# A decoder layer with a mixture of experts on one core: zero fills one batch earlier, the experts' first loads inside the attention part, and the first tile in another order

## The chip, the cores and the metric

One core of a Trainium2 chip runs the whole kernel in one launch. The metric is the device time of that launch in microseconds. Engines are called PE (matrix multiplier, with PEld for its weight loads), DVE (vector), ACT (scalar), POOL (GpSimd) and SP (the engine that here only issues transfers and waits).

## What is computed

Eight sequences of 256 tokens of width 256 go through one layer with a layer norm behind each of three blocks. Cut to what matters:

```
x = layernorm(x + self_attention(x))              # 16 heads, causal, gated queries
x = layernorm(x + cross_attention(x, ctx, mask))  # 16 heads, keys masked
g = softmax(x @ Wr); top2_w, top2_idx = top_k(g, 2); top2_w /= sum(top2_w)
hid = relu(x @ W1[e]); y[e] = hid @ W2[e]          # 8 experts, 256 -> 1024 -> 256
x = layernorm(x + sum over the two chosen experts of top2_w * y[e])
```

## The kernel before

**Two parts with a barrier between them.** `attention` is one block of five instruction streams, one for each engine, and `experts` is a second one. A block ends when all five streams have reached its end (L257 in the trace); only then does any engine start the next. The order within a stream is the order in which the code is written, and engines meet on counters (semaphores).

**Attention** runs `iteration(i, odd)` for i = 0 to 9. In iteration i the self attention of batch i, the first half of the cross attention of batch i-1 and the end of the cross attention and the routing of batch i-2 are interleaved head by head. Iteration 9 has only the end of batch 7 in it. Beside this, ACT fetches all 16 expert matrices through one buffer, `stage`, and DVE takes the largest magnitude of each (`measure`); POOL combines these over the partitions in iteration 8 (L567), and after the last iteration DVE makes the scales from them (L1258 to L1264).

**Routing** (`route(b, step)`, L1140 and on, DVE) picks two experts for each token, counts tokens for each expert in `R.run`, and turns expert and place into a row of the DRAM table `sorted_x`. Each expert has a region of 2304 rows there. POOL scatters each batch's tokens to their rows with four indirect transfers (L573). The experts' part reads whole tiles of 256 rows, so behind each expert's last row there must be zeros: after the last iteration DVE writes `R.rest`, the first free row of each expert (L1271), and SP fills 256 rows from there for each of the 8 experts (L477 to L481), reading a row number from memory before each. SP then waits for these fills and for the residual copies (L482, L483), POOL for the scatters (L577).

**The tile tables** come last on DVE (L1273 to L1291): `R.owner`, the expert of each of 23 tiles, and `R.source`, the tile's first row in `sorted_x`.

**Experts** runs `step(j, u, i)` for 23 tiles of 256 rows; with these inputs the last used tile is number 19. Weights and activations are split in two f16 numbers, high and low. Tile j needs
- on SP: `load_w1` (L1390, 1 MB), `load_w2` (L1397, 1 MB), `load_x` (L1404, 256 KB). In step j SP issues w1 of tile j+2, then w2 of tile j+1, which waits until `low_w2` of tile j-1 has released the buffer, then x of tile j+2;
- on ACT: `high_w1` (L1525), `high_w2` (L1532), the ReLUs of the hidden layer (L1544) and the store of the result of tile j-2;
- on DVE: `evac_x` (L1619, L1621), `low_hidden` (L1628), `low_w1` (L1640), `evac_y` (L1635), and `low_w2` for tiles 18 and up;
- on POOL: `low_w2` for tiles 0 to 17, in two instructions: L1448 scales `raw` in place, L1450 subtracts the high half;
- on PE: `transpose` of tile j+1 (L1478), `hidden` of tile j (L1490), `output` of tile j-1 (L1502), 4 + 48 + 48 matmuls.

Before its first `low_w1` DVE first makes the scales of each tile (L1583 to L1588), which ACT and POOL wait for, and then the tables for the gather at the end (L1592 to L1613). When the used tiles are stored, POOL gathers each token's two results with 32 indirect transfers (L1464), and DVE and ACT do the last layer norm.

```
        load_x(0, 0)
        load_w1(0)
        load_w1(1)
        load_w2(0)
        load_x(1, 1)
```

These are SP's first five loads in `experts`; DVE's start there is `low_w1(0)`, `low_w1(1)`, `evac_x(0, 0)`, then the steps.

## Time and profile before

| | |
|---|---|
| median of 3 runs | 917.03 us (914.03 to 917.83) |
| the profiled execution | 916.61 us, span in the trace 914.9 us |
| busy share PE / DVE / ACT / POOL | 77% / 63% / 40% / 39% |
| attention part | 0 to about 597.8 us |
| experts, 23 tiles | about 597.8 to 875 us |
| gather and last layer norm | 857 to 914.9 us |
| granted PE clock, mean | 0.909 |

A busy share is an average over parts that are bound by different things; POOL is busy four tenths of the span but nearly all of the time between 620 and 817 us. The chain of work that ended last is the view to begin with: it names, for each moment at the end, what released what.

### The profile page before, as it was taken

The page shows a single profiled execution, that of the slowest core. Times are in us where ns is not written, and L with a number is a line of the kernel's source. Part 1 is how long each engine was busy: PE and PEld are TensorE (multiplying, and loading weights), DVE is VectorE, ACT ScalarE, POOL GpSimd, SP SyncE. Part 2 cuts the span into 40 slices and gives each one's busy share as a digit, 9 for nine tenths or more (in the row PEclk, how much of TensorE's full clock was granted, in tenths as well). Part 3 has the DMA queues.
Part 4 walks back from the last instruction along what each step waited for, and adds up shares of the span by engine and source line. Part 5 has one row for each costly group of instructions (what it writes and reads, how often), then busy time and mean ns, then how long its engine had stood idle before and what let it go on. Part 6 is the DMA issues. An engine that isn't in the chain of part 4 may idle for free. (4 is left out here: it accounts for less than half of the span.)

```text
span 914.9 us, 16435 instructions
## 1 busy us (share of the span) xinstructions
PE 701.0 (77%) x6308; PEld 550.1 (60%) x6308; DVE 579.6 (63%) x1201; ACT 365.2 (40%) x617; POOL 353.0 (39%) x216
## 2 busy tenths in 40 slices
PE   3275688888988888879877667119999999999920
PEld 2154566665765666657655444118888887989820
DVE  8242575777775867758767271456766665788655
ACT  1022134434344443444444414026555554555313
POOL 6011122122240142212402101118999999960472
PEclk8587899999999999999999988559999999999975
DMA  4925964587667756696551500275756677668243
GB/s 127 218 67 67 140 120 97 78 128 120 107 127 92 128 119 108 96 146 118 114 81 59 71 13 25 103 262 183 272 201 240 230 241 277 223 223 276 64 141 118
DMA packets 101733, 128.57 MB, mean 141 GB/s; under 512 B 7672, under 2 KB 90520, under 8 KB 101656
## 3 DMA queue, kind: packets, MB, share of 16 engines
q1 hardware_dynamic: 81832, 96.32, 47.1%
q10 hardware_dynamic: 16752, 22.81, 7.9%
q0 software_dynamic: 3072, 8.39, 2.9%
q8 instruction: 50, 0.82, 0.4%
q14 instruction: 27, 0.22, 0.1%
HBM read 83.31 MB, written 16.53 MB: 109 GB/s over the span
## 5 line engine op out<-in xcount | busy, mean ns | idle before, releaser
L894 ACT ACTIVATE p<-ps 128x384 f32<-128x384 f32 (+1 forms) x256 | 131.5, 543 | 88.3 <-PE ps L660 44.2
L1490 PE MATMUL ph<-xTt,w 128*128 128x256 f16 x1104 | 127.9, 277 | 0.0
L1502 PE MATMUL py<-w,hid 128*128 128x256 f16 x1104 | 124.1, 273 | 0.0
L1046 DVE TENSOR_REDUCE cross_mx<-pm 128x2 f32<-128x512 f32 x128 | 84.1, 686 | 59.2 <-PE pm L631 59.2
L1490 PEld LDWEIGHTS ph<-xTt,w 128*128 128x128 f16 x1104 | 110.0, 100 | 14.1
L1502 PEld LDWEIGHTS py<-w,hid 128*128 128x128 f16 x1104 | 108.1, 98 | 12.5
L1448 POOL TENSOR_SCALAR raw<-raw,tile_scale 128x2048 f32<-128x2048 f32 x18 | 106.7, 5930 | 20.4 <-ACT w L1532 20.4
L1049 DVE TENSOR_REDUCE self_mx<-pm 128x3 f32<-128x384 f32 x128 | 68.2, 554 | 55.1 <-PE pm L636 54.0
L1544 ACT ACTIVATE hid<-ph 128x512 f16<-128x512 f32 x92 | 54.6, 597 | 97.0 <-PE ph L1490 97.0
L1450 POOL TENSOR_TENSOR w<-raw,w 128x2048 f16<-128x2048 f32 x18 | 89.3, 4963 | 1.5
L1628 DVE SCALAR_TENSOR_TENSOR hid<-ph,hid 128x512 f16<-128x512 f32 x92 | 61.9, 688 | 40.4 <-ACT hid L1544 40.4
L573 POOL DMA_INDIRECT sorted_x<-cross_out,slot x32 | 31.6, 989 | 139.6 <-DVE slot L1184 132.3
L1640 DVE SCALAR_TENSOR_TENSOR w<-raw,tile_scale,w 128x2048 f16<-128x2048 f32 x23 | 67.5, 2933 | 25.9 <-ACT w L1525 25.8
L635 PE MATMUL pm<-self_ks,self_qs 96*128 96x128 bf16 (+1 forms) x256 | 51.7, 259 | 36.9 <-DMA self_ks<-self_kp 27.7
L529 POOL CAST self_qp<-self_qf 128x512 bf16<-128x512 f32 x7 | 4.3, 616 | 188.4 <-DVE self_qf L1027 188.4
L631 PE MATMUL pm<-cross_ks,cross_qs 99*128 99x256 bf16 x256 | 49.6, 281 | 17.6 <-DMA cross_qs<-cross_qp 11.4
L1525 ACT ACTIVATE w<-raw,tile_scale 128x2048 f16<-128x2048 f32 x23 | 45.9, 1995 | 26.5 <-DMA raw<-w 26.5
L660 PE MATMUL ps<-cross_qs,cross_ks 102*128 102x256 bf16 x256 | 47.0, 278 | 12.3 <-ACT p L894 11.8
L635 PEld LDWEIGHTS pm<-self_ks,self_qs 96*128 96x128 bf16 x256 | 25.0, 101 | 51.8 <-issue 30.9
L1532 ACT ACTIVATE w<-raw,tile_scale 128x2048 f16<-128x2048 f32 x23 | 45.9, 1996 | 18.7 <-DMA raw<-w 18.7
L1464 POOL DMA_INDIRECT yg<-sorted_y,slot x32 | 32.9, 1028 | 50.0 <-DMA sorted_y<-yt 40.6
L636 PE MATMUL pm<-tri_qk,identb 128*128 128x128 bf16 x256 | 51.5, 230 | 0.0
(258 smaller groups left out, 1255.4 us busy)
## 6 DMA issues: line engine op xcount, KB each, us to landing
raw<-w SPq DMA_DIRECT2D x46, 1024.0 KB, 6.8
stage<-w ACTq DMA_DIRECT2D x16, 1024.0 KB, 6.5
self_qs<-self_qp SPq DMA_DIRECT2D x48, 128.0 KB, 7.6
self_ks<-self_kp SPq DMA_DIRECT2D x48, 128.0 KB, 9.0
cross_ks<-cross_kp SPq DMA_DIRECT2D x48, 128.0 KB, 5.5
cross_qs<-cross_qp SPq DMA_DIRECT2D x48, 128.0 KB, 4.7
xin<-sorted_x SPq DMA_DIRECT2D x23, 256.0 KB, 5.4
sorted_y<-yt ACTq DMA_DIRECT2D x23, 256.0 KB, 6.0
```

What stands on the lines that cost most here:

```text
L635: pe.matmul(bank[:, o:o + n], q[:, t * P:(t + 1) * P], k[:, 0:n], start=True, stop=False)
L636: last = pe.matmul(bank[:, o + n - P:o + n], identb[:], tri_qk[:], start=False, stop=True)
L894: act.activation(p[:, h % (2 * FOUR), 0:n], ps[:, h % 2, 0:n], ACT.Exp).then_inc(exp_done, 1)
L1046: last = dve.tensor_reduce(T.mx[:, :, h], bank.rearrange("p (t k) -> p t k", t=TT), X, ALU.max)
L1049: last = dve.tensor_reduce(T.mx[:, :, h], bank[:, 0:3 * P].rearrange("p (t k) -> p t k", t=3), X, ALU.max)
L1448: pool.tensor_scalar(raw2[:, u], raw2[:, u], scale[:, 1, j:j + 1], None, ALU.mult).then_inc(w2_scaled, 1)
L1450: pool.tensor_tensor(w2[:, j % 3, 1].rearrange("p k n -> p (k n)"), raw2[:, u], w2[:, j % 3, 0].rearrange("p k n -> p (k n)"), ALU.subtrac ...
L1490: last = pe.matmul(o, w1[:, u, a, k, f * P:(f + 1) * P], xT[:, u, b, k], start=(n == k == 0), stop=(n == len(PRODUCTS) - 1 and k == KT - 1))
L1502: last = pe.matmul(py[:, u, t * D:(t + 1) * D], hid[:, u, a, f, t * P:(t + 1) * P], w2[:, j % 3, b, f], start=(f == n == 0), stop=(f == FT ...
L1544: act.activation(hid[:, u, 0, 2 * f:2 * f + 2], ph[:, f].rearrange("p (f t) -> p f t", f=2), ACT.Relu)\
L1628: dve.scalar_tensor_tensor(hid[:, u, 1, 2 * f:2 * f + 2], ph[:, f].rearrange("p (f t) -> p f t", f=2), 0.0, hid[:, u, 0, 2 * f:2 * f + 2], ...
L1640: dve.scalar_tensor_tensor(w1[:, j % 2, 1].rearrange("p k n -> p (k n)"), raw1[:, j % 2], scale[:, 0, j:j + 1], w1[:, j % 2, 0].rearrange( ...
```

## The change

1. **Zero fills.** DVE writes `R.rest` at the end of the routing of batch 6 rather than 7, SP issues the eight fills at the end of iteration 8, each of 512 rows rather than 256 (one more batch can add up to 256 rows), and POOL waits for them (`room_cleared`) ahead of the scatter of batch 7.
2. **Buffers.** `raw1` and `xin`, the experts' buffers for w1 and x, become `Router` buffers that live through both parts; attention uses the same memory as `stage`, `raw` and its two `src` tiles.
3. **Loads inside attention.** After the last iteration SP loads w1 of tiles 0 and 1 when `R.owner` is there, then waits for `R.source` and for all scatters and loads x of tiles 0 and 1. In `experts` SP begins with `load_w2(0)`.
4. **DVE at the seam.** The scales of the matrices go to the start of iteration 9, `R.owner` is written ahead of `R.source`, the gate weights of batch 7 (`route(B - 1, 5)`) go behind the tables, and the scales of each tile are made before the barrier.
5. **First tile.** ACT and DVE treat w1 of tile 0 in two halves; `low_w1(1)` goes behind `evac_x(1)`. The tables for the gather go to the ends of steps 2 to 5.
6. **Filler matmuls.** 80 on PE after the last iteration, and 8 of f32 before the first transpose of `experts`.

```diff
@@ attention, SP
+            if i == B:
+                sp.wait_ge(rest_ready, 1)
+                for e in range(E):
+                    row = sp.value_load(R.rest[0:1, e:e + 1], min_val=0, max_val=E * ROOM - TILE - S)
+                    sp.dma_start(R.xs_d[bass.ds(row, TILE + S)].rearrange("(n p) d -> p n d", p=P),
+                                 R.zeros[:].unsqueeze(1).to_broadcast((P, (TILE + S) // P, D))).then_inc(room_cleared, 16)
         schedule(iteration)
-        sp.wait_ge(rest_ready, 1)
-        for e in range(E):
-            row = sp.value_load(R.rest[0:1, e:e + 1], min_val=0, max_val=E * ROOM - TILE)
-            sp.dma_start(R.xs_d[bass.ds(row, TILE)].rearrange("(n p) d -> p n d", p=P),
-                         R.zeros[:].unsqueeze(1).to_broadcast((P, TILE // P, D))).then_inc(mask_written, 16)
+        sp.wait_ge(owner_ready, 1)
+        sp.wait_ge(largest_ready, 2 * E)
+        sp.wait_ge(placed, 5)
+        for j in range(2):
+            expert = sp.value_load(R.owner[0:1, j:j + 1], min_val=0, max_val=E - 1)
+            sp.dma_start(R.raw1[:, j].rearrange("p (k n) -> p k n", k=KT),
+                         w_1[bass.ds(expert, 1)].rearrange("o (k p) n -> p (o k) n", p=P))\
+              .then_inc(R.w1_in[j], 16)
+        sp.wait_ge(source_ready, 1)
+        sp.wait_ge(scattered, 16 * TOP * TT * B)
+        for j in range(2):
+            row = sp.value_load(R.source[0:1, j:j + 1], min_val=0, max_val=E * ROOM)
+            sp.dma_start(R.xin[:, j], R.xs_d[bass.ds(row, TILE)].rearrange("(t p) d -> p t d", p=P))\
+              .then_inc(R.x_in[j], 16)
         sp.wait_ge(x2_written, 16 * B)
...
@@ attention, POOL
+                if i - 2 == B - 1:
+                    pool.wait_ge(room_cleared, 16 * E)
                 for k in range(TOP):
...
-        pool.wait_ge(scattered, 16 * TOP * TT * B)
@@ attention, PE
         schedule(iteration)
+        pe.wait_ge(max_read, C.through(B - 1))
+        fill(pm[:, 0, 0:P], FILL_END)
@@ attention, DVE
+            if step == 4 and b == B - 2:
+                dve.tensor_tensor(R.rest[:], R.run[:], R.room[:], ALU.add).then_inc(rest_ready, 1)
+            if step == 5:
...
         def iteration(i, odd):
+            if i == B + 1:
+                scales()
...
         setup.link(dve.tensor_reduce(owner_f[:], passed[:], X, ALU.add))
+        dve.tensor_scalar(R.owner[:], owner_f[:], float(E - 1), None, ALU.min).then_inc(owner_ready, 1)
...
@@ experts, SP
-        load_x(0, 0)
-        load_w1(0)
-        load_w1(1)
         load_w2(0)
-        load_x(1, 1)
@@ experts, PE
+        for _ in range(FILL_START):
+            pe.matmul(ph[:, 3, 0:P], identf[:], identf[:], start=True, stop=True)
@@ experts, ACT
-        act.wait_ge(scale_ready, 1)
-        high_w1(0)
+        for k in range(KT):
+            wait(act, w1_in[0], 16)
+            act.activation(w1[:, 0, 0, k], raw1[:, 0, k * F:(k + 1) * F], ACT.Identity, scale=scale[:, 0, 0:1])\
+               .then_inc(w1_high, 1)
         high_w1(1)
         high_w2(0)
@@ experts, DVE
-        low_w1(0)
-        low_w1(1)
+        for k in range(KT):
+            dve.wait_ge(w1_high, k + 1)
+            last = dve.scalar_tensor_tensor(w1[:, 0, 1, k], raw1[:, 0, k * F:(k + 1) * F], scale[:, 0, 0:1],
+                                            w1[:, 0, 0, k], ALU.mult, ALU.subtract)
+        last.then_inc(w1_low, 1)
         evac_x(0, 0)
         def step(j, u, i):
             if not (j == NTILE - 1):
                 evac_x(j + 1, 1 - u)
+            if j == 0:
+                low_w1(1)
             low_hidden(j, u)
             if j + 2 < NTILE:
                 low_w1(j + 2)
+            if j in (2, 3, 4, 5):
+                (slots, used_tiles, gates, factors)[j - 2]()
```

**SP at the seam, before** (line, operation, out<-in, shape, waits; TENSOR_LOAD reads a row or expert number). Here the fills stand behind the last residual copy (L471); of eight alike the last is shown.

```order
L471 DMA x<-cross_out 128x512 [waits cross_ln_done]
L479 TENSOR_LOAD rest [waits rest_ready]
...
L480 DMA sorted_x<-zeros 128x2x256
L257 UNCONDITIONAL_BRANCH [waits mask_written,x2_written]
L1387 UNCONDITIONAL_BRANCH [waits barrier_Pool_Activation_PE_DVE_SP_release]
...
L1408 DMA xin<-sorted_x 128x2x256
...
L1392 DMA raw<-w 128x2x1024
```

**SP at the seam, after the change.**

```order
L493 DMA sorted_x<-zeros 128x4x256
L485 DMA x<-cross_out 128x512 [waits cross_ln_done]
L503 TENSOR_LOAD owner [waits placed,largest_ready,owner_ready]
...
L504 DMA raw<-w 128x2x1024
...
L510 TENSOR_LOAD source [waits scattered,source_ready]
...
L511 DMA xin<-sorted_x 128x2x256
L268 UNCONDITIONAL_BRANCH [waits mask_written,x2_written]
L1430 UNCONDITIONAL_BRANCH [waits barrier_Pool_Activation_PE_DVE_SP_release]
...
L1443 DMA raw<-w 128x8x256
```

The fills (twice the columns) have moved ahead of the last residual copy, and two w1 loads and two x loads stand ahead of the barrier, with w2 of tile 0 the first load behind it.

**DVE at the start of `experts`, before** (the rows on tables stand between L1588 and L1640). `tile_scale` is what ACT and POOL wait for.

```order
L1588 TENSOR_REDUCE tile_scale<-owned_scale 128x23 [waits dve_chain2]
...
L1640 SCALAR_TENSOR_TENSOR w<-raw,tile_scale,w 128x2048 [waits w1_high,dve_chain2]
L1640 SCALAR_TENSOR_TENSOR w<-raw,tile_scale,w 128x2048 [waits w1_high]
L1619 TENSOR_SCALAR xTt<-pt 128x512 [waits t_done]
L1621 SCALAR_TENSOR_TENSOR xTt<-pt,xTt 128x512 [waits x_high]
L1619 TENSOR_SCALAR xTt<-pt 128x512 [waits t_done]
L1621 SCALAR_TENSOR_TENSOR xTt<-pt,xTt 128x512 [waits x_high]
L1628 SCALAR_TENSOR_TENSOR hid<-ph,hid 128x512 [waits relu_done] x4
```

**DVE at the start of `experts`, after the change.**

```order
L1618 UNCONDITIONAL_BRANCH [waits barrier_Pool_Activation_PE_DVE_SP_release]
L1689 SCALAR_TENSOR_TENSOR w<-raw,tile_scale,w 128x1024 [waits w1_high] x2
L1655 TENSOR_SCALAR xTt<-pt 128x512 [waits t_done]
L1657 SCALAR_TENSOR_TENSOR xTt<-pt,xTt 128x512 [waits x_high]
L1655 TENSOR_SCALAR xTt<-pt 128x512 [waits t_done]
L1657 SCALAR_TENSOR_TENSOR xTt<-pt,xTt 128x512 [waits x_high]
L1676 SCALAR_TENSOR_TENSOR w<-raw,tile_scale,w 128x2048 [waits w1_high]
L1664 SCALAR_TENSOR_TENSOR hid<-ph,hid 128x512 [waits relu_done] x4
L1676 SCALAR_TENSOR_TENSOR w<-raw,tile_scale,w 128x2048 [waits w1_high]
```

Nothing is left on DVE between the barrier and the first `low_w1`, which is in two halves, and the `low_w1` of tile 1 has moved behind both `evac_x`.

## Rows read from the trace of the kernel before

**Rows 1.** Chain that ended last: start us, us, what

```profile
743.91 5.63 POOL w L1450
...
751.42 7.64 DMA xin<-sorted_x
...
857.08 2.89 POOL yg L1464
```

**Rows 2.** Timeline, attention's end: start us, us, engine line op out<-in xcount [idle <-releaser]

```profile
551.98 0.17 DVE L1184 CAST slot<-slot_f 128x4 int32<-128x4 f32 x1
574.80 0.73 DVE L1130 TENSOR_SCALAR cross_out<-cross_an,cross_mv,cross_rstd 128x256 f32<-128x256 f32 x2
583.68 0.17 DVE L1184 CAST slot<-slot_f 128x4 int32<-128x4 f32 x1
586.59 9.03 SPq L480 DMA_DIRECT2D sorted_x<-zeros  x8
586.81 0.34 DVE L1281 TENSOR_REDUCE owner_f<-passed 128x23 f32<-128x184 f32 x1
587.92 0.96 POOL L573 DMA_INDIRECT sorted_x<-cross_out,slot  x1 [0.30 <-issue]
597.90 0.35 DVE L1583 TENSOR_TENSOR owned<-owner_f,expert_no 128x184 f32<-128x184 f32 x1 [8.49 <-PEq L257]
```

**Rows 3.** Timeline, first tile of the experts

```profile
599.79 1.53 SPq L1392 DMA_DIRECT2D raw<-w  x2
605.91 2.00 ACT L1525 ACTIVATE w<-raw,tile_scale 128x2048 f16<-128x2048 f32 x1 [25.99 <-DMA raw<-w]
612.75 0.68 DVE L1619 TENSOR_SCALAR xTt<-pt 128x512 f16<-128x512 f32 x1
613.62 5.46 POOL L1448 TENSOR_SCALAR raw<-raw,tile_scale 128x2048 f32<-128x2048 f32 x1 [14.79 <-ACT w L1532]
614.31 1.09 PE L1478 MATMUL pt<-ident,xin 128*128 128x128 f32 x4 [11.75 <-DVE xTt L1621]
615.19 7.52 PE L1490 MATMUL ph<-xTt,w 128*128 128x256 f16 x48
625.26 2.35 DVE L1640 SCALAR_TENSOR_TENSOR w<-raw,tile_scale,w 128x2048 f16<-128x2048 f32 x1 [1.20 <-ACT w L1525]
```

**Rows 4.** Timeline, POOL and DVE in the later tiles

```profile
627.22 5.70 POOL L1448 TENSOR_SCALAR raw<-raw,tile_scale 128x2048 f32<-128x2048 f32 x1 [3.98 <-ACT w L1532]
...
631.25 2.34 DVE L1640 SCALAR_TENSOR_TENSOR w<-raw,tile_scale,w 128x2048 f16<-128x2048 f32 x1
...
653.64 4.08 POOL L1450 TENSOR_TENSOR w<-raw,w 128x2048 f16<-128x2048 f32 x1
...
654.10 5.77 DVE L1640 SCALAR_TENSOR_TENSOR w<-raw,tile_scale,w 128x2048 f16<-128x2048 f32 x1 [1.20 <-ACT w L1525]
...
657.71 7.47 POOL L1448 TENSOR_SCALAR raw<-raw,tile_scale 128x2048 f32<-128x2048 f32 x1
...
812.42 4.08 POOL L1450 TENSOR_TENSOR w<-raw,w 128x2048 f16<-128x2048 f32 x1
```

**Rows 5.** Timeline, PE in the experts' part

```profile
815.85 5.40 PE L1490 MATMUL ph<-xTt,w 128*128 128x256 f16 x48
...
826.76 5.40 PE L1490 MATMUL ph<-xTt,w 128*128 128x256 f16 x48
```

**Rows 6.** Waits of PE, 612 to 880 us: total us, times, longest

```profile
PE pt L1478 <- DMA xin<-sorted_x: 4.1, 4, 2.3
```

**Rows 7.** Busy time by stretch: PE, PEld, DVE, ACT, POOL, PE clock, DMA share, GB/s

```profile
40.00:41.00 1.00, 0.90 (x7) 0.47 (x4) 0.50 (x2) 0.00 (x0) 0.00 (x0) 0.50 1.10 390
590.00:597.00 7.00, 0.00 (x0) 0.00 (x0) 0.00 (x0) 0.00 (x0) 0.00 (x0) 0.50 0.66 235
```

**Rows 8.** DMA issues, with KB each and us to landing: 580 to 625, then 611.0 to 611.8

```profile
sorted_x<-cross_out,slot POOLq DMA_INDIRECT x4, 2.6
...
raw<-w SPq DMA_DIRECT2D x1, 1024.0 KB, 5.0
```

138 lines of the change are left out of this document (73 added, 65 removed).

## The prediction

> **What bounds the kernel now.** I read the chain of waits first. It ends in the gather, 32 indirect transfers on POOL that begin at 857.08 us when the used tiles are stored [rows 1]; behind them nothing changes, so the end moves with the last used tiles. Ahead of them the chain runs over POOL's `low_w2`, then over a load of x, then over PE: at 743.91 + 5.63 = 749.5 us POOL releases a buffer, SP issues w2 and behind it x at 751.42, that takes 7.64 us, and the next thing in the chain is the transpose that waited for it [rows 1]. SP's queue thus ties PE to POOL: x of a tile comes up to 9.5 us behind the end of `low_w2` two tiles back. PE waited for x four times, 4.1 us in all [rows 6]. So there are two clocks in the experts' part. PE needs 826.76 - 815.85 = 10.91 us a tile when nothing holds it [rows 5]. POOL's `low_w2` of tiles 1 to 17 runs from 627.22 to 812.42 + 4.08 = 816.5 us [rows 4], 189.3 us or 11.13 a tile: POOL is the slower. PE's hidden layer of tile 19 begins at 826.76, 10.3 us behind POOL's end: little slack is left over the 9.5 and the transpose. What the change is worth is how much earlier **both** start; the smaller of the two gains is nearly what the end gets.
>
> Then the timeline at the seam. Batch 7's slot numbers are ready at 583.85, the last scatter leaves POOL at 588.9, but the eight fills run 586.59 to 595.62 on SP [rows 2], 1.13 us each, paced by SP since the DMA engines are busy only 0.66 [rows 7]. The next part starts at about 597.8, DVE's first instruction of it at 597.90. There PE's first matmul of the hidden layer begins at 615.19 and POOL at 613.62 [rows 3]: 17.4 and 15.8 us in which PE has eight transposes, and all wait for w1 and w2 (ACT until 605.91 [rows 3]) and then for ACT and DVE to split them. The granted clock at the seam is 0.50, the 1.2 GHz level [rows 7].
>
> **The change, part by part.**
>
> *Fills one batch early.* They start at 552.15, behind `slot` of batch 6 [rows 2]. They are 8 x 512 KB, 4.2 MB. The rate lies between the 235 GB/s of the fills now and the 390 GB/s of a saturated stretch early in the kernel, in which a fill of 1.8 MB ran too [rows 7]: 18 to 11 us, so they end between 563 and 572 us. Attention's own transfers there are a scatter and a residual copy. The first to need anything of it is the layer norm of batch 7 at 574.80, which waits for the scatter of batch 6, then the scatter of batch 7 at 584.1 (`room_cleared`). Cost nothing, covered by 3 to 12 us; if the cover is gone, each us over is a us on the end. DVE's one more instruction, `rest`, is as short as its neighbours (0.17 us) and stands behind `slot`, so nobody waits for it but SP.
>
> *Start of the experts' part.* Between `slot` and the table chain seven or eight short DVE instructions leave (gate steps, scales, `rest`), some 1.1 us: `owner_f`, now there at 587.15 [rows 2], comes at 586.0 and `owner` 0.2 later. SP issues two w1 loads at the pace of its fills, 1.13 us each, until 588.5, and waits for the scatters. Now these land 2.6 us after issue [rows 8]; the last leaves at 587.92 + 0.96 = 588.9, so 591.5. Behind 2 MB of w1 loads it may take up to the 5.0 us of a 1 MB load [rows 8], 593.9. I take 592.3. Two x loads, 2.3 us, and the barrier 0.2: the part starts at 594.8, **3.0 us earlier** (1.4 to 3.8). PE's 80 filler matmuls end before that: DVE has read batch 7's counts before 583.68 [rows 2], and 128 columns at 1.2 GHz are 0.107 us, so 80 of them last 8.5 us, to 592. DVE, whose last instruction before the barrier was ready to leave 8.49 us before 597.90 [rows 2] and which now has some eight more to do, ends near 591.
>
> *First tile, PE.* All from the start of the part. ACT's halves of w1 take 1.0 us each (2.00 for the whole, [rows 3]), DVE's 1.2 (2.35 for the whole): `low_w1(0)` ends at 3.8. PE waits for its identity on POOL, 1.2, then 8 fillers and 4 transposes at 0.27 each (1.09 for four [rows 3]), 3.3: the first `evac_x` starts at 4.5. Now it is 2.44 us from there to the first hidden matmul (612.75 to 615.19, [rows 3]), so PE begins at **7.0 instead of 17.4: 10.4 us**, 13.4 with the earlier start.
>
> *First tile, POOL.* w2(0) is issued at 0.8 and lands 5.0 us later as a load with nothing ahead of it [rows 8]; the bound is the 6.1 us that the first w1 load took (599.79 to 605.91, [rows 3]). ACT has finished both w1 by 4.4, so w2's high half runs 5.8 to 7.8; POOL's L1448 7.9 to 13.4 (5.46), L1450 to 17.5 (4.08). The second `low_w2` waits for ACT and for DVE. `low_w1(2)`, which ACT's high half of w1(2) released at 625.26, 10.1 us behind the first hidden matmul [rows 3], is due at 17.1, just ahead of the end of L1450; ACT goes on with w2(1) for 1.9 us more, to 19.0.
>
> Here the rows show a lock. DVE's `low_w1` takes 5.77 us at 654.10 for 2.35 of work, until POOL's L1450 has ended; POOL's L1448 then takes 7.47 at 657.71 instead of the 5.46 of the first [rows 3, 4]. But the one at 631.25 takes 2.34 inside POOL's L1448 [rows 4]: that instruction holds nobody off. So `low_w1(2)` runs 17.4 to 19.8 and the second `low_w2` begins at **19.8 instead of 29.4: 9.6 us**, 12.6 with the earlier start. With the load at 6.1 us L1450 ends at 18.6 and that is 20.9: 8.5.
>
> The Trainium skill (SBUF — State Buffer, Who interferes with whom) says that a DVE instruction with two SBUF inputs and a GpSimd instruction that reads SBUF exclude each other for their whole length, whichever comes second. The trace agrees for L1450 and for L1448 behind DVE, not for DVE behind L1448. By the rule in full `low_w1(1)` at 8.7 would wait for the whole L1448, to 13.4, the second `low_w2` would begin near 22, and the total gain would be about 10.4: 906.6 us, inside the forecast's own range below.
>
> *Tables in steps 2 to 5.* Now they cost nothing (they run in the wait for w1). Moved, they are 3 to 5 DVE instructions in each of four steps, an estimated 1 to 1.5 us a step at the 0.17 to 0.35 us of their kind [rows 2] and more for the four of 256 columns; DVE is busy 63% of the span, so it has room. Six of them have two SBUF inputs: each may wait for L1450, up to 4.08 us, and hold POOL for at most 0.4. That can make DVE late by a few us in four steps. On POOL: 0 to 2 us; I take 0.4.
>
> *Sum.* POOL's clock 12.6 - 0.4 = **12.2 us**; PE's 13.4 doesn't bind. Against the profiled execution, 916.6 - 12.2 = 904.4; the median of the runs is 0.4 above it, so 904.8.
>
> **The rivals.**
>
> *POOL loses more of it (21%).* For: in the first tiles DVE and POOL now meet where before POOL had not begun; the last scatter sits behind 2 MB of loads. Against: one `low_w1` a tile can cost at most 2 us, and did at most tiles before. Start 1.4 us earlier, the second `low_w2` 6.6 to 8.5 earlier, 0.4 to 2 for tables: a gain of 6 to 9.5, 907.5 to 911; say **909**.
>
> *PE's clock counts (12%).* PE waited 4.1 us for x in all [rows 6]. If the loads land in time for POOL's faster tiles, and the fillers bring the first hidden layer from 7.52 us to the 5.40 of later ones [rows 3, 5], the gain is PE's 13.4 plus up to 2: **902**, at best 900.5.
>
> *No change (8%).* The start moves, but SP's queue meets POOL later and the first tiles give it back, or scatters and x loads push the barrier to 597.8 again: a gain under 4.6 us, about **914**. Against: the time at the first tile goes because loads have landed, not because of order.
>
> *Slower (3%).* The fills are twice as large and run beside the scatter of batch 6, on which batch 7's layer norm waits. If 4.2 MB hold this up to T, the cross attention's end slips by T - 575. To be slower than before it must exceed the 12.2 us gain, T over 587, a rate under 4.2 MB / 35 us = 120 GB/s, half of the slowest fills seen. At 100 GB/s: 594, **924** with what else goes late.
>
> **How the numbers follow.** 56% for the forecast, 903 to 907; with the rivals' 21, 12, 8 and 3. The range 900.5 to 911.5 takes in the first two and leaves out some 11%. Half a percent, 4.6 us, is about what a measurement of this kernel can tell from no change: faster than 912.4 are the forecast and the first two rivals, 0.89; same 0.08; slower 0.03.
>
> **What would show it.** Fills between 552 and 572 us and none at the seam; batch 7's layer norm still at 574.8; the experts' part starting near 595; the first hidden matmul 7 us later, POOL's second `low_w2` 20 us later; then 11.1 us a tile on POOL and the gather at about 845. Wrong if the barrier stays at 597, if w2(0) lands over 7 us after its issue, or if POOL needs more than 11.4 us a tile.

## The result and the profile after

| | before | after the change |
|---|---|---|
| median (lowest to highest), 20 runs each | 916.62 us (908.43 to 926.75) | 908.42 us (904.68 to 919.87) |
| span of the profiled execution | 914.9 us | 906.0 us |
| busy share PE / DVE / ACT / POOL | 77 / 63 / 40 / 39% | 79 / 67 / 40 / 39% |
| granted PE clock, mean | 0.909 | 0.917 |

The ratio after to before is **0.9934, with a 95% interval of 0.9909 to 0.996**: faster by 6.1 us, with 3.7 to 8.3 us as the interval's ends. It compares the fast runs alone and isn't the quotient of the two medians, which lie 8.2 us apart. The forecast was 12.2 us. The kernel is faster, by half of what was forecast, or two thirds of it by the medians.

**How the traces are compared.** The attention part differs by some us from execution to execution of any kernel: in the two profiled ones the slot numbers of batch 7 are written at 583.68 [rows 2] and at 580.46. Of these 3.2 us 3.1 are there already at those of batch 6 (551.98 [rows 2] and 548.86, next fence), before the first of the early fills. So I count from these slot numbers, in five pieces: to POOL's first instruction of `experts` (a memset, 0.3 us behind the start of that part), from there to the first matmul of the hidden layer of tile 0, and then to the hidden layers of tiles 3, 8 and 21. From tile 21's to the end of the span it is 66.3 us before and 66.2 after, so nothing is lost behind it.

| from batch 7's slot numbers, us | before | after | gained |
|---|---|---|---|
| to POOL's memset | 14.50 | 13.69 | 0.81 |
| to the hidden layer of tile 0 | 17.01 | 7.44 | 9.57 |
| to that of tile 3 | 30.95 | 32.73 | -1.78 |
| to that of tile 8 | 55.83 | 62.53 | **-6.70** |
| to that of tile 21 | 146.63 | 142.94 | 3.69 |
| sum | 264.92 | 259.33 | 5.59 |

The sum, 5.6 us, is close to the 6.1 us of the ratio. The gain is largest at the first matmul (10.4 us), and 8.5 us of it go again by tile 8.

The timeline of the kernel after, attention's end and the seam (start us, us, engine line op out<-in xcount [idle <-releaser]):

```profile
548.86 0.17 DVE L1218 CAST slot<-slot_f 128x4 int32<-128x4 f32 x1
550.16 12.79 SPq L493 DMA_DIRECT2D sorted_x<-zeros  x8
571.56 0.74 DVE L1164 TENSOR_SCALAR cross_out<-cross_an,cross_mv,cross_rstd 128x256 f32<-128x256 f32 x2
580.46 0.17 DVE L1218 CAST slot<-slot_f 128x4 int32<-128x4 f32 x1
583.44 1.58 SPq L504 DMA_DIRECT2D raw<-w  x2
584.70 1.01 POOL L606 DMA_INDIRECT sorted_x<-cross_out,slot  x1 [0.30 <-issue]
591.79 1.52 SPq L511 DMA_DIRECT2D xin<-sorted_x  x2
594.15 0.20 POOL L1476 MEMSET ident<- 128x128 f32 x1 [8.45 <-POOLq L268]
594.57 0.38 SPq L1443 DMA_DIRECT2D raw<-w  x1
```

From `slot` of batch 6 to the layer norm of batch 7 it is 571.56 - 548.86 = 22.70 us, and it was 574.80 - 551.98 = 22.82 [rows 2]: the fills, now at 550.16, delay nothing. The last scatter leaves POOL at 585.71, but SP issues its first load of x, for which it waits for the scatters, only at 591.79, 6.1 us later. Two w1 loads stand just ahead (583.44).

The same view, the first tile:

```profile
595.03 2.48 DVE L1689 SCALAR_TENSOR_TENSOR w<-raw,tile_scale,w 128x1024 f16<-128x1024 f32 x2 [8.12 <-ACT w L1594]
600.56 2.00 ACT L1571 ACTIVATE w<-raw,tile_scale 128x2048 f16<-128x2048 f32 x1 [2.63 <-DMA raw<-w]
601.59 5.40 PE L1529 MATMUL ph<-xTt,w 128*128 128x256 f16 x48
603.12 2.34 DVE L1676 SCALAR_TENSOR_TENSOR w<-raw,tile_scale,w 128x2048 f16<-128x2048 f32 x1
604.39 6.41 POOL L1484 TENSOR_SCALAR raw<-raw,tile_scale 128x2048 f32<-128x2048 f32 x1 [9.59 <-issue]
610.88 4.95 POOL L1486 TENSOR_TENSOR w<-raw,w 128x2048 f16<-128x2048 f32 x1
615.81 5.44 POOL L1484 TENSOR_SCALAR raw<-raw,tile_scale 128x2048 f32<-128x2048 f32 x1
```

These answer to [rows 3]: the hidden layer at 601.59 (was 615.19) and at once in 5.40 us (was 7.52), `low_w1(1)` behind the first `evac_x`, and POOL's second `low_w2` at 615.81 (was 627.22).

The same view, tiles 3 to 6, all engines and ACT's queue (ACTq). This is where the time goes:

```profile
649.59 4.82 DVE L1635 TENSOR_SCALAR stores<-stores_f 128x2 int32<-128x2 f32 x1
654.53 0.68 DVE L1671 COPY yt<-py 128x512 f32<-128x512 f32 x1
658.55 5.43 POOL L1484 TENSOR_SCALAR raw<-raw,tile_scale 128x2048 f32<-128x2048 f32 x1
658.85 5.55 DVE L1676 SCALAR_TENSOR_TENSOR w<-raw,tile_scale,w 128x2048 f16<-128x2048 f32 x1
664.06 4.26 POOL L1486 TENSOR_TENSOR w<-raw,w 128x2048 f16<-128x2048 f32 x1
664.32 4.04 DVE L1639 TENSOR_TENSOR gs<-wk 128x16 f32<-128x16 f32 x1
669.11 0.69 DVE L1671 COPY yt<-py 128x512 f32<-128x512 f32 x1
669.83 0.37 ACTq L1576 DMA_DIRECT2D sorted_y<-yt  x1
670.30 2.00 ACT L1571 ACTIVATE w<-raw,tile_scale 128x2048 f16<-128x2048 f32 x1 [5.09 <-DVE yt L1671]
671.26 1.09 PE L1517 MATMUL pt<-ident,xin 128*128 128x128 f32 x4 [3.34 <-DVE xTt L1657]
672.14 6.52 PE L1529 MATMUL ph<-xTt,w 128*128 128x256 f16 x48
672.40 5.44 POOL L1484 TENSOR_SCALAR raw<-raw,tile_scale 128x2048 f32<-128x2048 f32 x1 [4.07 <-ACT w L1571]
```

Read it upwards. POOL waits 4.07 us for ACT's high half of w2 (L1571). ACT stood idle for 5.09 us because the store of a result is ahead of L1571 in its queue, and the store waits for `evac_y` (L1671) on DVE. DVE was late with that because the tables that the change put ahead of `evac_y` ran into POOL's instructions: `gs` (L1639), 16 columns wide, took 4.04 us, until POOL's L1486 had ended at 668.32. The `low_w1` ahead of it took 5.55 for 2.35 of work. A step earlier an instruction of two columns (L1635) took 4.82 us.

PE is held by the same lateness on a shorter way. Behind `evac_y` on DVE's queue stands the next `evac_x`, and PE waited 3.34 us for it before the transposes at 671.26. Its waits for `evac_x` in tiles 3 to 8 are 0.80, 3.34 and 1.44 us, and it never waits for POOL there. Behind the longest of them the granted clock is 0.83 (670 to 680), and the hidden layer takes 6.52 us instead of 5.40. From hidden layer to hidden layer tiles 3 to 8 take 10.92, 12.04, 14.86, 13.80 and 10.91 us.

POOL's wait matters for what follows. POOL and DVE both go on from the late `evac_y`, so the next `low_w1` (673.43) starts 1.03 us behind POOL's L1484 and waits again.

The waits of POOL and PE, 612 to 880 us (total us, times, longest), after:

```profile
POOL raw L1484 <- ACT w L1571: 9.3, 3, 4.3
PE pt L1517 <- DVE xTt L1657: 5.6, 3, 3.3
PE pt L1517 <- DMA xin<-sorted_x: 1.8, 2, 1.6
```

PE's waits for x have fallen from 4.1 us [rows 6] to 1.8; waits for `evac_x` are in their place. The later part and the gather, timeline:

```profile
804.32 5.63 POOL L1486 TENSOR_TENSOR w<-raw,w 128x2048 f16<-128x2048 f32 x1
848.25 2.92 POOL L1500 DMA_INDIRECT yg<-sorted_y,slot  x1 [38.29 <-DMA sorted_y<-yt]
```

POOL's last `low_w2` ends at 809.95. From the second on that is 194.1 us for 17, 11.42 a tile, against 11.13 before. The prediction had set 11.4 as the value over which it would be wrong. Counted from the slot numbers, POOL's last `low_w2` ends only 3.3 us sooner than before (232.8 and 229.5 us), while the hidden layer of tile 21 begins 5.6 us sooner: in the later tiles POOL's pace is not what sets the end. The gather starts at 848.25, not at 845.

### The profile page after: what moved, and what is told of

It reads as the page before. It is cut to its first block and busy times, and to the rows that moved or that the text cites. A ratio compares the mean times of both kernels' runs of the same rounds, so it can differ in the third digit from the quotient of the medians.

```text
span 906.0 us, 16628 instructions
## 1 busy us (share of the span) xinstructions
PE 712.1 (79%) x6404; PEld 559.8 (62%) x6404; DVE 607.5 (67%) x1202; ACT 366.2 (40%) x618; POOL 351.7 (39%) x216
## 5 line engine op out<-in xcount | busy, mean ns | idle before, releaser
L1529 PE MATMUL ph<-xTt,w 128*128 128x256 f16 x1104 | 125.4, 274 | 0.0
L1484 POOL TENSOR_SCALAR raw<-raw,tile_scale 128x2048 f32<-128x2048 f32 x18 | 110.7, 6151 | 18.9 <-issue 9.6
L1583 ACT ACTIVATE hid<-ph 128x512 f16<-128x512 f32 x92 | 54.8, 597 | 87.5 <-PE ph L1529 87.5
L1676 DVE SCALAR_TENSOR_TENSOR w<-raw,tile_scale,w 128x2048 f16<-128x2048 f32 x22 | 78.7, 3578 | 15.4 <-ACT w L1564 15.4
L1486 POOL TENSOR_TENSOR w<-raw,w 128x2048 f16<-128x2048 f32 x18 | 84.3, 4685 | 1.5
L1664 DVE SCALAR_TENSOR_TENSOR hid<-ph,hid 128x512 f16<-128x512 f32 x92 | 60.0, 686 | 20.6 <-ACT hid L1583 20.5
L1571 ACT ACTIVATE w<-raw,tile_scale 128x2048 f16<-128x2048 f32 x23 | 46.0, 1998 | 31.4 <-DMA raw<-w 19.7
L696 PE MATMUL ps<-self_qs,self_ks 99*128 99x256 bf16 (+1 forms) x256 | 50.5, 256 | 3.0 <-ACT p L928 2.7
```

The costliest lines, as they stand in the source:

```text
L1484: pool.tensor_scalar(raw2[:, u], raw2[:, u], scale[:, 1, j:j + 1], None, ALU.mult).then_inc(w2_scaled, 1)
L1486: pool.tensor_tensor(w2[:, j % 3, 1].rearrange("p k n -> p (k n)"), raw2[:, u], w2[:, j % 3, 0].rearrange("p k n -> p (k n)"), ALU.subtrac ...
L1529: last = pe.matmul(o, w1[:, u, a, k, f * P:(f + 1) * P], xT[:, u, b, k], start=(n == k == 0), stop=(n == len(PRODUCTS) - 1 and k == KT - 1))
L1571: act.activation(w2[:, j % 3, 0].rearrange("p k n -> p (k n)"), raw2[:, j % 2], ACT.Identity, scale=scale[:, 1, j:j + 1]).then_inc(w2_high, 1)
L1664: dve.scalar_tensor_tensor(hid[:, u, 1, 2 * f:2 * f + 2], ph[:, f].rearrange("p (f t) -> p f t", f=2), 0.0, hid[:, u, 0, 2 * f:2 * f + 2], ...
L1676: dve.scalar_tensor_tensor(w1[:, j % 2, 1].rearrange("p k n -> p (k n)"), raw1[:, j % 2], scale[:, 0, j:j + 1], w1[:, j % 2, 0].rearrange( ...
```

## The experiments

The theory after this reading (**order and lock**): the seam gives back little because 2 MB of loads stand ahead of the scatters, and 6 to 7 us are lost in tiles 3 to 8 because the tables stand ahead of `evac_y`. The rival ones: it is DVE's load, whatever the kind of instruction; or the loss has nothing to do with the tables. All ratios are to the kernel before, run beside on the same chip. The medians come from several chips, on which the kernel before had 915.2 to 917.8 us, so kernels are compared by their ratios. The pieces come from one profiled execution each and have no interval.

| kernel | median us (lowest to highest) | ratio, 95% interval | slot to memset | to tile 0 | to 3 | to 8 | to 21 | sum |
|---|---|---|---|---|---|---|---|---|
| before | 916.62 | | 14.50 | 17.01 | 30.95 | 55.83 | 146.63 | 264.92 |
| the change | 908.42 | 0.9934 [0.9909, 0.996] | 13.69 | 7.44 | 32.73 | 62.53 | 142.94 | 259.33 |
| e1_tables_early | 901.97 (896.99 to 909.07) | 0.9855 [0.9809, 0.9901] | 14.00 | 6.70 | 33.16 | 56.07 | 145.07 | 255.00 |
| e2_tables_start | 907.49 (902.71 to 916.9) | 0.9896 [0.9855, 0.9937] | 13.66 | 8.76 | 31.15 | 55.57 | 145.69 | 254.83 |
| e3_one_input | 902.93 (900.89 to 906.74) | 0.9868 [0.982, 0.9915] | 14.07 | 7.15 | 32.82 | 54.78 | 145.84 | 254.66 |
| e4_two_inputs | 902.36 (900.74 to 904.45) | 0.9856 [0.9811, 0.9901] | 14.00 | 7.28 | 32.94 | 56.67 | 145.43 | 256.32 |
| e5_y_first | 904.69 (901.49 to 911.66) | 0.9851 [0.9806, 0.9896] | 14.07 | 6.79 | 32.85 | 55.39 | 145.87 | 254.97 |
| f1_fills_only | 911.51 (908.24 to 917.76) | 0.9955 [0.9922, 0.9987] | 10.06 | 17.84 | 30.58 | 56.94 | 144.16 | 259.58 |
| f2_w1_last | 912.63 (905.87 to 919.21) | 0.9949 [0.9913, 0.9986] | 12.24 | 9.18 | 33.85 | 60.92 | 143.79 | 259.98 |
| f3_no_filler | 912.68 (908.12 to 922.29) | 0.9928 [0.9899, 0.9958] | 13.67 | 5.71 | 35.98 | 60.94 | 143.04 | 259.34 |
| g1_pool_6 | 902.15 (893.46 to 905.18) | 0.9808 [0.9765, 0.9851] | 14.31 | 7.90 | 36.13 | 56.25 | 141.92 | 256.51 |
| g2_one_w1 | 904.23 (898.43 to 920.9) | 0.9853 [0.9802, 0.9904] | 13.83 | 6.67 | 34.94 | 56.42 | 146.57 | 258.43 |
| g3_both | 902.0 (896.71 to 904.12) | 0.9811 [0.9774, 0.9849] | 13.88 | 7.90 | 34.10 | 56.46 | 141.92 | 254.26 |
| g4_pool_1 | 898.88 (894.23 to 903.98) | 0.9822 [0.9784, 0.986] | 14.35 | 7.89 | 33.76 | 54.58 | 141.92 | 252.50 |

The pieces are those of the table above.

### e1_tables_early: the tables ahead of the barrier

```diff
         route(B - 1, 5)
+        setup.link(dve.scalar_tensor_tensor(t_at, over(R.first[:].unsqueeze(1), (P, NT, E)), float(TILE),
+                                            R.place[:], ALU.mult, ALU.add))
+        setup.link(dve.tensor_tensor(tpw, R.pick[:], over(t_at.unsqueeze(1), (P, TOP, NT, E)), ALU.mult))
+        setup.link(dve.tensor_reduce(t_slot_f, tpw, X, ALU.add))
...
-            if j in (2, 3, 4, 5):
-                (slots, used_tiles, gates, factors)[j - 2]()
```

The instructions of `slots`, `used_tiles`, `gates` and `factors` follow the gate weights of batch 7 on DVE in attention; their temporaries lie in a buffer that attention no longer uses.

> The changed kernel with the gather's tables (15 DVE instructions) ahead of the barrier instead of in steps 2 to 5. The stretch from the first hidden matmul of tile 3 to that of tile 8 is 55.8 us before and 62.5 us in the changed kernel. Theory A (the tables in steps 2 to 5 lose it): 54.6 to 56.5 us here, and a total 5 to 7 us below the changed kernel, ratio to before 0.985 to 0.988. Theory B (the stretch is slow because POOL and the x loads now stand in another phase to PE, whatever DVE does besides): 61 us or more again, ratio as the changed kernel's 0.993. DVE had 6.9 idle us ahead of the barrier and the tables take 4.3, so neither expects a later barrier.

Measured: 0.9855 [0.9809, 0.9901], and 56.07 us from tile 3 to tile 8 instead of 62.53. Waits of POOL and PE, 600 to 840 us: none of POOL for ACT is left, PE waits for x again.

```profile
POOL raw L1503 <- issue: 8.7, 1, 8.7
PE pt L1534 <- DMA xin<-sorted_x: 7.3, 7, 2.0
```

The seam is not longer for it (14.00 us, 13.69 in the changed kernel): DVE has room there, since all wait for the scatters. So **the tables' place cost 4.3 us** by the pieces (259.33 - 255.00). The ratios' centres differ by 0.0079, 7 us, with intervals that lie just apart.

### e2_tables_start: the tables at the start of experts, where they were before

```diff
+        for table in (slots, used_tiles, gates, factors):
+            table()
         for k in range(KT):
             dve.wait_ge(w1_high, k + 1)
...
-            if j in (2, 3, 4, 5):
-                (slots, used_tiles, gates, factors)[j - 2]()
```

> The changed kernel with the tables in their old place, ahead of the first low_w1 in the experts' part. Theory A: 3 to 8 in 54.6 to 56.5 us, but the first hidden matmul about 2.5 to 3.5 us later than in the changed kernel (DVE has 4.2 us of tables, PE's fillers and first transpose cover some), ratio to before 0.988 to 0.991. Theory B: 61 us or more and the later start, ratio 0.995 or more.

Measured: the first matmul comes 8.76 us behind the memset, 1.3 later than in the changed kernel, and yet tile 3 comes no later (8.76 + 31.15 = 39.9, 7.44 + 32.73 = 40.2). The expectation was 2.5 to 3.5 later. In the changed kernel PE waits 1.88 us for POOL's first `low_w2` and 2.7 us for x in the first three tiles, in e2 none for POOL and 0.7 for x: the later start takes the place of these waits. By the pieces it is as good as e1 (254.83). Its ratio, 0.9896 [0.9855, 0.9937], does not tell it from e1, nor clearly from the changed kernel.

### e3_one_input and e4_two_inputs: dummy instructions in the tables' old steps

Both are e1 with three additional DVE instructions of 256 columns at the ends of steps 2 to 5, whose result nobody reads; they are work that is not part of the layer.

```diff
+            if j in (2, 3, 4, 5):
+                for _ in range(3):
+                    c.link(dve.tensor_reduce(dslot[:], dpw[:, 0], X, ALU.add))
```

for e3, and for e4

```diff
+                    c.link(dve.tensor_tensor(dpw[:, 1], R.pick[:], dpw[:, 0], ALU.mult))
```

> Kernel e1_tables_early with three DVE reductions of 256 columns (one SBUF input each, 0.42 us, each waiting for the last) in each of steps 2 to 5, as much work as the tables. The two forms of theory A part here. A-lock (an instruction with two SBUF inputs stands until POOL's L1486 ends): a reduction waits for nothing, 3 to 8 in at most 57 us, ratio as e1. A-load (DVE has no room for 1.3 us more a step): 3 to 8 in 60 us or more. Theory B expects 61 us.

> Kernel e1_tables_early with three DVE multiplications of 256 columns (two SBUF inputs each, 0.42 us) in each of steps 2 to 5. A-lock: single instructions of 4 us where 0.42 is the work, 3 to 8 in 60 to 63 us, ratio as the changed kernel's 0.993. A-load: the same as e3_one_input, with instructions of 0.42 us. Theory B expects 61 us, as in all four.

Measured, timeline of e3:

```profile
645.63 7.49 POOL L1505 TENSOR_SCALAR raw<-raw,tile_scale 128x2048 f32<-128x2048 f32 x1
647.73 1.31 DVE L1697 TENSOR_REDUCE dslot<-dpw 128x32 f32<-128x256 f32 x3
```

and of e4:

```profile
628.56 5.75 DVE L1668 SCALAR_TENSOR_TENSOR w<-raw,tile_scale,w 128x2048 f16<-128x2048 f32 x1 [1.20 <-ACT w L1583]
632.14 7.73 POOL L1505 TENSOR_SCALAR raw<-raw,tile_scale 128x2048 f32<-128x2048 f32 x1
634.24 4.64 DVE L1697 TENSOR_TENSOR dpw<-pick,dpw 128x256 f32<-128x256 f32 x3
...
643.24 2.95 DVE L1668 SCALAR_TENSOR_TENSOR w<-raw,tile_scale,w 128x2048 f16<-128x2048 f32 x1
```

The kind decides: three reductions take 1.31 us inside POOL's L1505, three multiplications with two inputs 4.64 us at the same place, 3.3 us more. But the total hardly moves: 54.8 and 56.7 us from tile 3 to tile 8, where the theory expected 60 or more for e4. **That was wrong.** The last row says why: `low_w1` took 5.9 to 6.0 us in e3's steps (its wait for POOL's second instruction) and takes 2.95 here, since it comes later in POOL's cycle. One wait took most of the place of another. A lock wait in itself is not the loss, and two in one step ahead of `evac_y` are not either: in the first of these steps `low_w1` (5.75 us at 628.56) and the multiplications (4.64 us) both waited, and the next tiles kept their pace (10.91 and 11.12 us). What sets the tables of the changed kernel apart is not isolated. Two things in its rows are absent here: an instruction that POOL's L1484 holds to its very end (L1635), and table instructions that meet POOL's L1486 from its start on (`gs` at 664.32, `pw` at 678.17, 4.04 and 4.29 us).

### e5_y_first: the tables behind evac_y

```diff
             if j + 2 < NTILE:
                 low_w1(j + 2)
-            if j in (2, 3, 4, 5):
-                (slots, used_tiles, gates, factors)[j - 2]()
...
                 evac_y(j - 1, 1 - u, i - 1 + u)
+            if j in (2, 3, 4, 5):
+                (slots, used_tiles, gates, factors)[j - 2]()
```

> The changed kernel with the table groups of steps 2 to 5 behind evac_y instead of ahead of it; nothing else. In the changed kernel POOL waited 9.3 us in all for ACT's high_w2, and ACT for DVE's yt (5.09 us once). Theory: the tables cost because evac_y stands behind them, ACT's store waits for evac_y, and high_w2 stands behind the store. Then POOL's waits for high_w2 fall under 3 us, the first hidden matmuls of tiles 3 and 8 lie at most 58 us apart (62.5 in the changed kernel), ratio to before 0.985 to 0.989. Rival: DVE's lateness itself holds PE (evac_x and low_hidden of the next tile are late just the same): 60 us or more, ratio 0.992 to 0.994.

Measured: the same tables in the same steps, and 0.9851 [0.9806, 0.9896]; tile 3 to tile 8 takes 55.39 us (62.53 in the changed kernel). Timeline:

```profile
654.75 7.49 POOL L1484 TENSOR_SCALAR raw<-raw,tile_scale 128x2048 f32<-128x2048 f32 x1
656.85 0.68 DVE L1671 COPY yt<-py 128x512 f32<-128x512 f32 x1
657.45 3.09 DVE L1631 TENSOR_TENSOR used<-tile_no,behind 128x23 f32<-128x23 f32 x1
660.97 1.28 DVE L1635 TENSOR_SCALAR stores<-stores_f 128x2 int32<-128x2 f32 x1
661.22 2.00 ACT L1571 ACTIVATE w<-raw,tile_scale 128x2048 f16<-128x2048 f32 x1
```

The lock waits are still there (3.09 us for an instruction of 23 columns), but `evac_y` is ahead of them, so ACT's L1571 starts at 661.22, while POOL is still in the instruction before. POOL's waits from 600 to 860 us name ACT nowhere, and PE's wait for `evac_x` is 1.8 us in all, 1.6 of it in the first tile. This shows that **the loss was the order of the four tables and `evac_y`**, and neither DVE's load nor the lock alone. The edit moves two lines, and its interval lies wholly under the changed kernel's. By which of two ways the late `evac_y` costs the time is not shown: through ACT's queue and POOL, or through the `evac_x` behind it to PE. This run takes away both waits at once, and a kernel whose store stands behind `high_w2` on ACT, which would part them, was not run.

### f1_fills_only: the kernel before with the early fills alone

```diff
+            if i == B:
+                sp.wait_ge(rest_ready, 1)
+                for e in range(E):
...
-        sp.wait_ge(rest_ready, 1)
-        for e in range(E):
...
-        sp.wait_ge(mask_written, 16 * (3 + E))
+        sp.wait_ge(mask_written, 16 * 3)
```

It goes with `rest` in the routing of batch 6 and POOL's wait for the fills ahead of batch 7's scatters, as in the change.

> The kernel before with part 1 of the change alone: the fills one batch early and of 512 rows, all else as before. SP's 9.0 us of fills leave the seam; the barrier then waits for POOL's scatters, that land 2.6 us after the last issue. From batch 7's slot to the first instruction of POOL in the experts' part it is 14.5 us before; 8 to 9 expected here, the first tile unchanged (17 us from there to the first hidden matmul), a gain of 5.5 to 6.5 us, ratio 0.993 to 0.994. If the fills delay the scatter of batch 6, layer norm 7 slips and the ratio is 0.997 or more. In the changed kernel this stretch is 13.7 us, so nearly all that the early fills give is spent there on loads.

Measured: 0.9955 [0.9922, 0.9987], and the seam falls from 14.50 to 10.06 us (8 to 9 had been expected). **By the pieces this one edit gives 5.3 us, nearly all that the whole change gives (5.6).** By the ratio it is 4.1 us (1.2 to 7.1), less than the 0.993 to 0.994 expected and not told apart from the change's 6.1. Timeline:

```profile
588.09 0.97 POOL L579 DMA_INDIRECT sorted_x<-cross_out,slot  x1 [0.30 <-issue]
593.91 0.20 POOL L1444 MEMSET ident<- 128x128 f32 x1 [4.85 <-POOLq L257]
```

From the end of the last scatter's issue to the next part it is 4.85 us. In f2 (next) SP sees the scatters landed after at most 2.3 us. What the other 2.6 us or more are is not seen in a trace; the prediction had 0.2 for a barrier.

### f2_w1_last: the two w1 loads behind the two x loads

```diff
-        for j in range(2):
-            expert = sp.value_load(R.owner[0:1, j:j + 1], min_val=0, max_val=E - 1)
...
         sp.wait_ge(source_ready, 1)
         sp.wait_ge(scattered, 16 * TOP * TT * B)
...
+        for j in range(2):
+            expert = sp.value_load(R.owner[0:1, j:j + 1], min_val=0, max_val=E - 1)
...
```

> The changed kernel with the two w1 loads behind the x loads at the end of attention. In it the scatters landed 5.3 us after the last left POOL, against 2.6 before. If w1's 2 MB ahead of them is the cause, SP issues the first x load 2.6 to 3.0 us after the last scatter left POOL, and the barrier stays within 0.7 us of where it was (w1's issues, 2.3 us, now follow). If the time is the completion wait of the indirect transfers itself, the first x load still comes over 5 us after. In both, w1 lands 4 to 6 us later, so the first hidden matmul is 3 to 5 us later: ratio 0.996 to 0.998.

Timeline of SP's queue and POOL:

```profile
582.12 1.00 POOL L606 DMA_INDIRECT sorted_x<-cross_out,slot  x1 [0.30 <-issue]
585.39 1.59 SPq L506 DMA_DIRECT2D xin<-sorted_x  x2
587.76 1.52 SPq L510 DMA_DIRECT2D raw<-w  x2
590.12 0.20 POOL L1476 MEMSET ident<- 128x128 f32 x1 [7.00 <-POOLq L268]
```

The first x load is issued 2.3 us behind the last scatter, against 6.1 with 2 MB of w1 ahead: **the early w1 loads hold the scatters up by 3.8 us.** The part starts 1.5 us sooner, but w1 is missing then and the first matmul stands 1.7 us further behind that start, 0.3 us later in all where 3 to 5 had been expected: no net gain (259.98). The ratio, 0.9949 [0.9913, 0.9986], is not told from the changed kernel's.

### f3_no_filler: without the filler matmuls

```diff
-FILL_END = 80
-FILL_START = 8
+FILL_END = 0
+FILL_START = 0
```

> The changed kernel without the 80 and the 8 filler matmuls. The clock at the first hidden layer falls from the 2.4 to the 1.2 GHz level and this takes 7.5 us instead of 5.4. If POOL's chain sets the end, the total is unchanged within 1.5 us of the changed kernel (ratio 0.992 to 0.995), since POOL's first low_w2 does not wait for PE. If PE's chain does, 2 us more: 0.9955 or more.

Measured: 0.9928 [0.9899, 0.9958], no difference from the changed kernel. Busy time by stretch of f3 (PE, PEld, DVE, ACT, POOL, PE clock, DMA share, GB/s), in which the first hidden layer stands at 609.43:

```profile
600.00:610.00 10.00, 2.56 (x11) 2.01 (x12) 4.09 (x5) 4.08 (x3) 0.50 (x2) 0.50 0.73 206
```

and of the changed kernel, with the first hidden layer at 601.59:

```profile
600.00:610.00 10.00, 7.77 (x69) 6.82 (x70) 7.52 (x10) 6.77 (x7) 5.61 (x1) 1.00 0.88 314
```

In this execution of the changed kernel the first hidden layer runs at the full 2.4 GHz; without the fillers the clock is at 0.50, 1.2 GHz, until behind the start of that layer, which takes 6.83 us instead of 5.40. The fillers don't bring this every time: e2, f2, g1, g3 and g4 have the same ones, and there that layer took 7.92, 7.47, 6.39, 6.59 and 6.36 us. And PE then waits for POOL's first `low_w2` in either case, and starts 1.7 us sooner without the eight fillers ahead of its first transpose (5.71 against 7.44). The sum is the same (259.34): PE isn't what ends last there.

### g1 to g4: towards a better kernel

All start from e1. g1 has the low half of w2 on DVE from tile 6 on, g4 from tile 1 on (`POOL_TILES = 1`); g2 loads w1 of tile 1 behind x instead of ahead of the scatters' wait; g3 is g1 and g2 together.

```diff
-POOL_TILES = 18
+POOL_TILES = 6
...
-        for j in range(2):
+        for j in (0,):
             expert = sp.value_load(R.owner[0:1, j:j + 1], min_val=0, max_val=E - 1)
...
+        for j in (1,):
+            expert = sp.value_load(R.owner[0:1, j:j + 1], min_val=0, max_val=E - 1)
...
```

> The tables ahead of the barrier (as in e1), and the low half of w2 on DVE from tile 6 on instead of tile 18. Theory: from tile 6 on POOL is idle, no instruction of DVE waits for a lock, and the loads of w2 and x are no longer tied to POOL's 9.5 to 11 us. DVE's work a tile is what it is at tiles 18 to 21 now, 26.7 us busy in 30 us at 10.92 us a tile, so PE sets the pace: from the hidden layer of tile 8 to that of tile 19 120.1 us (11 x 10.92) where the tables-early kernel took 123.2. Median 899, about 3 us under that kernel. Rival A: DVE, at 89 percent in order, becomes the bound: 11.3 us or more a tile, 124 us or more, no gain. Rival B: PE goes on waiting for x for another reason (SP's queue holds x behind w2 whichever engine frees it): 122 to 123 us and 901 to 902.

> The tables ahead of the barrier (as in e1), and of the two early w1 loads only that of tile 0 ahead of the scatters' wait; that of tile 1 goes behind the two x loads. Theory: the last scatter of attention lands late because 2 MB of w1 stand ahead of it; with 1 MB it lands 1 to 2 us sooner, so the barrier comes 12.5 to 13 us after the slot numbers of batch 7 (13.7 in the changed kernel, 12.2 with both loads behind), and the first hidden matmul still 6.7 to 7.4 us behind POOL's first memset, since w1 of tile 0 is there. POOL's first instruction on w2 waits for w2 of tile 0, not for w1 of tile 1. Median 901, a gain of 1 us that the intervals may not tell from none. Rival: ACT's high half of w1 of tile 1 stands ahead of that of w2 of tile 0 in its queue and comes late: POOL's first end on w2 slips by 1 us or more and the gain is nil, 902 to 903.

> Both: tables ahead of the barrier, one w1 load ahead of the scatters' wait, low half of w2 on DVE from tile 6 on. If the two gains are separate (one at the seam, one in the later tiles) they add: 898. If the later tiles are set by PE from there on, an earlier start is kept whole to the end; if they are set by loads, the time stays at that of the kernel with POOL up to tile 5, 899 to 900.

> The tables ahead of the barrier (as in e1), and only the low half of w2 of tile 0 on POOL; DVE does all others. Theory: with POOL out from the second tile on there is no lock and no 9.5 to 11 us instruction pair in any tile, so the hidden layers follow at PE's 10.92 us from the second on: from tile 3 to tile 8 54.6 us (56.1 in the tables-early kernel, 56.3 with POOL up to tile 5) and from tile 8 to tile 19 120.1 us. The time is 897 to 900, 2 to 5 us under the tables-early kernel. Rival A: in the first tiles DVE has low_w1 and low_w2 of several tiles at once and becomes late; the first three steps then take 36 us or more instead of 33.2, and the time is 901 to 903 as with POOL up to tile 5. Rival B: DVE's pace is above 10.92 where it starts late and can never catch up at 89 percent busy; steps of 11.3 us or more, over 904.

Measured: from tile 8 to tile 21 g1, g3 and g4 take 141.92 us, 13 times 10.92, PE's own pace, where kernels with POOL up to tile 17 take 142.9 to 146.6. Busy time by stretch of g4:

```profile
700.00:800.00 100.00, 100.00 (x919) 90.04 (x917) 83.33 (x84) 56.14 (x56) 0.00 (x0) 1.00 0.73 241
```

and of e1:

```profile
700.00:800.00 100.00, 98.59 (x898) 87.88 (x897) 70.18 (x73) 54.59 (x54) 99.25 (x19) 1.00 0.68 230
```

DVE takes the low half of w2 in 2.35 us (POOL takes 9.6 to 13.6 in the kernel before, waits for DVE included) and is still only 83% busy; PE never stops. POOL did a job that DVE had room for, and with it went the lock waits and the tie of SP's queue to POOL. That DVE would become the bound is ruled out for these tiles.

In the first tiles g4 is not free of loss: from tile 1 to tile 2 it takes 16.2 us, with PE waiting for POOL's one `low_w2` and its next output layer at a lower granted clock (0.66 in 615 to 620), 7.08 us instead of 5.40:

```profile
602.01 6.89 POOL L1503 TENSOR_SCALAR raw<-raw,tile_scale 128x2048 f32<-128x2048 f32 x1 [9.61 <-issue]
608.98 5.85 POOL L1505 TENSOR_TENSOR w<-raw,w 128x2048 f16<-128x2048 f32 x1
614.89 7.08 PE L1558 MATMUL py<-w,hid 128*128 128x256 f16 x48 [3.21 <-POOL w L1505]
```

g1's expected 899 was missed by 3 us in the median: its first three tiles took 36.1 us instead of e1's 33.2, which ate most of the gain behind tile 8 in that execution. The clock has a part in it: three layers of these tiles took 6.39, 7.08 and 7.07 us instead of 5.40, at a granted clock of 0.51 (600 to 605), 0.85 and 0.81 (615 to 625) and 0.88 (640 to 650). g2's earlier scatters did not come through (x load 5.1 us behind the last scatter, with 1 MB ahead; the part 13.8 us behind the slot numbers, where 12.5 to 13 had been expected). g3, expected at 898, had 902.0. Neither g2 nor g3 is told from its partner by the ratios.

g4 has the lowest median and the smallest sum of pieces, **898.88 us, ratio 0.9822 [0.9784, 0.986]**: by its interval 13 to 20 us under the kernel before, clearly under the changed one. Which kernel is best is open: by the ratios g1 (0.9808) and g3 (0.9811) lie lower still, all these intervals and those of e1 and e5 overlap, and only the pieces (252.50 against 255.00 for e1) speak for g4.

## Why the prediction was half right

The time lay in the range. The gain, 6.1 us, is that of the first rival, "POOL loses more of it", at its lower end (6 us), but it isn't added up as there: the start gave 0.8 (that rival had 1.4), the tables cost 6.7 (it had 0.4 to 2), and 3.7 came back in the later tiles, in no one's sum. That the time fell into the range is in part luck. Step by step:

**Fills.** "Cost nothing" held: they were issued from 550.16 to 562.95 and had landed by about 566.5 (the last issue at 562.6, a median of 3.9 us to landing), ahead of all that waits for them, and f1 shows what they bring. The prediction did not see how much: it gave 3.0 us to the start for fills and early loads together. Fills alone give 4.4 there; the early loads took 3.6 of it back.

**Start, 3.0 us: 0.8 measured.** The failed term is the landing of the scatters, "591.5, behind 2 MB of w1 loads up to 593.9, I take 592.3", that is 3.4 us behind the last issue. It was 6.1, outside the bounds. The 5.0 us of a 1 MB load [rows 8] was no bound for what stands behind two of them. f2 shows the cause (2.3 us without them). The barrier's 0.2 us is a second number without a row: f1 has 2.6 us or more there, with POOL last.

**First matmul, 7.0 us behind the start: 7.44 behind the memset, about 7.8 behind the start**, 9.6 of the forecast 10.4 us. The eight fillers stand in the trace as 16 matmuls and took 3.78 us, where the transposes' 0.27 us each had made 2.2 of them.

**POOL's second low_w2, 19.8: about 22.** Its first instruction was due at 7.9 and came 10.2 behind the memset. w2(0) landed 6.0 us after its issue (the far bound that the prediction named). ACT had split it at 602.56, yet L1484 began 1.8 us later, where it was 0.2 before. No row names what held it; DVE's `low_w1(1)` doesn't, since in e2 the gap is 1.6 us with that instruction still to come. `low_w1(1)`, at work until 605.46, made L1484 take 6.41 for the 5.46 of before, and the next `low_w1` made L1486 take 4.95 for 4.08. The gain of 9.6 became 7.4. The prediction's other figure, "near 22", fits by luck: it had DVE wait for POOL there, and in the trace `low_w1(1)` came first.

**"That instruction holds nobody off": wrong.** The Trainium skill (SBUF — State Buffer, Who interferes with whom) says that the two exclude each other for their whole length. Rows of this case now show something between: `low_w1` begun 0.3 us after POOL's L1484 at 658.55 takes 5.55 us, at 672.40 and 686.47, where it began 1.03 us after POOL, 4.82. All three ended 5.85 us behind POOL's start, which is 3.5 us of waiting and 2.35 of work. The experiments bear this out at its edge: begun 3.23 us behind POOL `low_w1` took 2.61 (f2, 627.98), begun 3.49 behind 2.36 (e5, 705.76), begun 3.81 behind 2.35 (f3, 640.50). So POOL's one-input instruction holds off a two-input one of DVE for its first 3.5 us and not for its last 1.9. Before the change `low_w1` never came in less than 4.0 us behind an L1448's start (631.25 in the one from 627.22 [rows 4]), and I read a matter of phase as a property of the instruction.

**Tables, 0.4 us: 6.7 from tile 3 to tile 8.** The mis-sized term that decided. The prediction had the parts: "each may wait for L1450, up to 4.08 us", "that can make DVE late by a few us in four steps". It then gave DVE's 37% of idle time as room and took 0.4 us, for what the tables would hold POOL themselves. (It also counted six instructions with two SBUF inputs; the kernel has eight.) It never asked **what stands behind the tables on DVE's queue and who waits for that**: `evac_y`, and behind it both the next `evac_x`, for which PE waits, and the store on ACT's queue, ACT's high half of w2 behind the store, and then POOL. e5 shows that moving them behind `evac_y` takes it all away.

**The later tiles gave 3.7 us back** (146.63 to 142.94), which was not in the sum: PE's waits for x [rows 6], which come from SP's queue behind POOL, mostly fell out where PE was late itself; this is my reading, no run was made for it. The kernels that lose nothing from tile 3 to tile 8 get little of it (e1 145.07, e5 145.87), so of the 6.7 us only 4.3 to 4.4 are won back by moving the tables. Together: 13.4 forecast for PE's start, 10.4 measured, less 1.8 and 6.7, plus 3.7, 5.6.

**The rivals.** "PE's clock counts": the clock was full at the first tile, as it said, and f3 shows that this buys nothing while POOL's first `low_w2` is awaited. "No change" and "slower": the fills held nothing up. That POOL's clock sets the end, and PE's doesn't bind, held in the changed kernel for the first tiles only; one queue was not followed to who waits for it.
